# Attention with fp32 queries and projection, normalisation on ScalarE, corrections on GpSimd, and one form of softmax unit

## What was changed

The query and projection products become one plain fp32 matmul each in place of three fp32r ones, so the split of their weights, of `xt` and of `ot` goes. The normalisation moves from VectorE to ScalarE (GpSimd makes its shift). The queries' low part is now made by GpSimd from a full fp32 copy that ScalarE evicts as well. The projection bias, formerly a matmul, is added to the residual rows by GpSimd. `NARROW` becomes empty: all four units are shifted and summed on VectorE.

```diff
-    NARROW = (1,)
+    NARROW = ()
...
-        norm = Norm(core, name, ctx)
+        norm = Norm(core, name, ctx, on_act=True)
...
             def queries(b):
                 pe.wait_ge(xt_done, upto(b, 1))
-                if isinstance(b, int) and b == 0:
-                    pe.wait_ge(w_split, 2)
                 for m in range(KC):
                     for k in range(KC):
-                        last = split3(pe, c.ps[:, F_BANK, m * S:(m + 1) * S], [w[:, k, m * P:(m + 1) * P] for w in wq_s],
-                                      [x[:, k, :] for x in xt], k == 0, k == KC - 1)
+                        last = pe.matmul(c.ps[:, F_BANK, m * S:(m + 1) * S], wq[:, k, m * P:(m + 1) * P], xt[:, k, :],
+                                         start=k == 0, stop=k == KC - 1)
                 last.then_inc(q_banked, 1)
...
                     for m in range(KC):
-                        split3(pe, to, [x[:, m, t * P:(t + 1) * P] for x in ot], [w[:, m, :] for w in wo_s], m == 0, False)
-                    last = pe.matmul(to, c.ones_sq_r[:, :], bo_rows[:, :], start=False, stop=True)
+                        last = pe.matmul(to, ot[:, m, t * P:(t + 1) * P], wo[:, m, :], start=m == 0, stop=m == KC - 1)
...
@@ VectorE, step
-                if exists(e):
-                    o_low(e, 1)
...
-                if exists(g):
-                    norm.dve_xn(v, g, p, lambda v: v.wait_ge(norm.turned, upto(b, 1)))
...
-                if exists(g):
-                    x_low(g)
...
-                if exists(b):
-                    o_low(b, 0)
-                if exists(f):
                     sums(f, q, 2)
-                if exists(g):
-                    q_low(g, p)
...
@@ ScalarE, step
                     exps(f, q, 1)
                     place_values(f, q)
+                if exists(g):
+                    norm.act_xn(a, g, p, lambda a: a.wait_ge(norm.turned, upto(b, 1)))
...
                     for m in range(KC):
                         a.activation(qt[0][:, p, m, :], c.ps[:, F_BANK, m * S:(m + 1) * S], ACT.Identity,
                                      bias=bias_col[:, 0, m:m + 1]).then_inc(qt_hi_done, 1)
+                    if second(g, 1):
+                        a.wait_ge(qt_done, upto(f, 1))
+                    for m in range(KC):
+                        a.activation(q_full[:, m, :], c.ps[:, F_BANK, m * S:(m + 1) * S], ACT.Identity,
+                                     bias=bias_col[:, 0, m:m + 1]).then_inc(q_full_done, 1)
...
@@ GpSimd
+            def q_low(b, p):
+
+                g_.wait_ge(q_full_done, upto(b, KC))
+                if second(b):
+                    g_.wait_ge(scored, upto(b - 2, U))
+                g_.tensor_tensor(qt[1][:, p, :, :], q_full[:, :, :], qt[0][:, p, :, :].bitcast(F32), ALU.subtract).then_inc(qt_done, 1)
...
+            def add_bias(b):
+
+                if isinstance(b, int) and b == 0:
+                    g_.wait_ge(row_loaded, 16)
+                g_.wait_ge(norm.xn_done, upto(b, TB))
+                rows = c.x[:, bass.ds(b * TB, TB), :]
+                g_.tensor_tensor(rows, rows, bo_wide[:, :].unsqueeze(1).broadcast_to([P, TB, D]), ALU.add).then_inc(x_biased, 1)
...
                 if exists(g):
                     repeat(g, p)
+                if exists(g):
+                    add_bias(g)
                 if exists(f):
                     scale(f, q, 2)
+                if exists(g):
+                    q_low(g, p)
```

More of the change, by code:

```diff
@@ L878, in attention @@
         wq, wk, wv, wo = (core.w_att[:, i * KC * D:(i + 1) * KC * D].rearrange("p (k n) -> p k n", k=KC) for i in range(4))
-        bias_col, bo_row = c.att_bias_col[name], sb("bo_row", [1, D])
-        norm = Norm(core, name, ctx)
-        wq_s = [sb("wq_hi", [P, KC, D], F32R), sb("wq_lo", [P, KC, D], F32R)]
-        wo_s = [sb("wo_hi", [P, KC, D], F32R), sb("wo_lo", [P, KC, D], F32R)]
-        bo_rows = sb("bo_rows", [P, D], F32R)
+        bias_col, bo_wide = c.att_bias_col[name], sb("bo_wide", [P, D])
+        norm = Norm(core, name, ctx, on_act=True)
         kt = [sb("kt_hi", [P, KC, B * S2], F32R), sb("kt_lo", [P, KC, B * S2], F32R)]
@@ L887, in attention @@
         v13 = sb("v13", [HC * R13, 2, 2, P])
-        xt = [sb("xt_hi", [P, KC, S], F32R), sb("xt_lo", [P, KC, S], F32R)]
+        xt = sb("xt", [P, KC, S])
+        q_full = sb("q_full", [P, KC, S])
         qt = [sb("qt_hi", [P, 2, KC, S], F32R), sb("qt_lo", [P, 2, KC, S], F32R)]
@@ L898, in attention @@
         pt13 = sb("pt13", [HC * R13, 2, S])
-        ot = [sb("ot_hi", [P, KC, S], F32R), sb("ot_lo", [P, KC, S], F32R)]
+        ot = sb("ot", [P, KC, S])
         if masked:
             mask_i, mask_add = c.mask_i, sb("mask_add", [P, TB, S2], BF16)
-        bias_ready, row_loaded = sem("bias_ready"), sem("row_loaded")
+        mask_ready, row_loaded, x_biased = sem("mask_ready"), sem("row_loaded"), sem("x_biased")
         kt_banked, kt_hi_done, kt_done = sem("kt_banked"), sem("kt_hi_done"), sem("kt_done")
-        w_hi_done, w_split = sem("w_hi_done"), sem("w_split")
         v64_zero, rep_done, v_banked = sem("v64_zero"), sem("rep_done"), sem("v_banked")
         v64_done, v13_done = sem("v64_done"), sem("v13_done")
-        xt_hi_done, xt_done, q_banked = sem("xt_hi_done"), sem("xt_done"), sem("q_banked")
-        qt_hi_done, qt_done, ot_hi_done = sem("qt_hi_done"), sem("qt_done"), sem("ot_hi_done")
+        xt_done, q_banked = sem("xt_done"), sem("q_banked")
+        qt_hi_done, qt_done = sem("qt_hi_done"), sem("qt_done")
+        q_full_done = sem("q_full_done")
         k_diag_done = sem("k_diag_done")
@@ L931, in _ @@
         def _(sp):
-            sp.dma_start(bo_row[:, :], c.io[f"{name}_bias_row"]).then_inc(row_loaded, 16)
+            sp.dma_start(bo_wide[:, :], c.io[f"{name}_bias_row"].broadcast_to([P, D])).then_inc(row_loaded, 16)
             prefetch(sp)
@@ L953, in turn_x @@
                 if second(b, 1):
-                    pe.wait_ge(qt_done, upto(b - 1, KC))
+                    pe.wait_ge(q_full_done, upto(b - 1, KC))
                 norm.pe_turn(pe, b, p, F_BANK)
@@ L968, in scores @@
                 m, t = n // TB, n % TB
+                if masked and n == 0 and isinstance(b, int) and b == 0:
+                    pe.wait_ge(mask_ready, 1)
                 if n == 0:
-                    pe.wait_ge(qt_done, upto(b, KC))
+                    pe.wait_ge(qt_done, upto(b, 1))
                     pe.wait_ge(k_diag_done, upto(b, 2))
@@ L1043, in project @@
                 pe.wait_ge(ot_done, upto(b, KC))
-                if isinstance(b, int) and b == 0:
-                    pe.wait_ge(bias_ready, 4 if masked else 3)
                 for t in range(TB):
@@ L1095, in _ @@
             if masked:
[L1096 to L1105, removed]
+                v.tensor_scalar(mask_add[:, :, :], mask_i[:, :, :], 1.0, -1e30, ALU.is_equal, ALU.mult).then_inc(mask_ready, 1)
             def keys_low(w0, w1):
@@ L1113, in keys_low @@
                                            kt[0][:, m, cols].bitcast(F32), ALU.add, ALU.subtract).then_inc(kt_done, 1)
[L1115 to L1138, removed]
             def max_shift(b, p, n):
@@ L1185, in step @@
                     v.wait_ge(y_banked, upto(e, 1))
+                    v.wait_ge(x_biased, upto(e, 1))
                     rows = c.x[:, bass.ds(e * TB, TB), :]
@@ L1216, in _ @@
             a.wait_ge(*c.loaded[name])
-            for raw_w, (hi, _) in ((wq, wq_s), (wo, wo_s)):
-                a.activation(hi[:, :, :], raw_w, ACT.Copy).then_inc(w_hi_done, 1)
             def keys_high(w0, w1):
@@ L1268, in keep_o @@
                     a.wait_ge(y_banked, upto(b - 1, 1))
-                a.activation(ot[0][:, m, :], c.ps[:, O_BANK, m * S:(m + 1) * S], ACT.Identity,
-                             bias=bias_col[:, 2, m:m + 1]).then_inc(ot_hi_done, 1)
+                a.activation(ot[:, m, :], c.ps[:, O_BANK, m * S:(m + 1) * S], ACT.Identity,
+                             bias=bias_col[:, 2, m:m + 1]).then_inc(ot_done, 1)
             def step(b, p):
@@ L1291, in step @@
                         a.wait_ge(q_banked, upto(f, 1))
-                    a.activation(xt[0][:, :, :], c.ps[:, F_BANK, :].rearrange("p (k s) -> p k s", k=KC), ACT.Copy).then_inc(xt_hi_done, 1)
+                    a.activation(xt[:, :, :], c.ps[:, F_BANK, :].rearrange("p (k s) -> p k s", k=KC), ACT.Copy).then_inc(xt_done, 1)
                 if exists(b):
```

## What the kernel has to compute

```python
def _L1_xattn_ref(x_q, x_k, x_v, W_Q, b_Q, W_K, b_K, W_V, b_V, W_O, b_O):
    Q = (x_q @ W_Q + b_Q).reshape(B, L, H, dk).transpose(0, 2, 1, 3)
    K = (x_k @ W_K + b_K).reshape(B, S, H, dk).transpose(0, 2, 1, 3)
    V = (x_v @ W_V + b_V).reshape(B, S, H, dk).transpose(0, 2, 1, 3)
    scores = jnp.einsum('bhld,bhsd->bhls', Q, K) / jnp.sqrt(jnp.float32(dk))
    attn = jax.nn.softmax(scores, axis=-1)
    ctx = jnp.einsum('bhls,bhsd->bhld', attn, V)
    ctx = ctx.transpose(0, 2, 1, 3).reshape(B, L, H * dk)
    return ctx @ W_O + b_O
...
x = x + _L1_xattn_ref(_layernorm(x, axis=-1), ctx_1024, ctx_1024, L1_xattn_W_Q, ...)
```

## Baseline

| what | value |
|---|---|
| time, median of 3 runs | 2353.97 us (2353.08 to 2355.91) |
| the profiled execution | 2352.73 us, span 2350.9 us, mean granted clock 0.934 |
| busy over the span | TensorE 82%, VectorE 73%, ScalarE 48%, GpSimd 42% |
| the four eviction forms of L1, 620 to 780 us: `L_ot_lo`, `L_qt_lo`, `L_qt_hi`, `L_ot_hi` | 479, 479, 469 and 473 ns each, two of each in a batch |
| shift and sum of a wide unit on VectorE, same stretch | 800 and 785 ns |
| one exponential of the narrow unit on ScalarE, same stretch | 336 ns each, starts some 300 ns apart; one wide unit 713 ns |

### One profiled run, no edit

One profiled execution on the slowest core, in us unless ns is written; L12 is line 12 of the kernel. 1 busy time (PEld: TensorE's weight loads), 2 busy tenths in 40 slices (PEclk: granted clock), 3 DMA queues, 4 the chain that ended last, 5 costly groups with the idle time before them and its releaser, 6 DMA issues. The chain is left out here.

```text
span 2350.9 us, 45451 instructions
## 1 busy us (share of the span) xinstructions
PE 1924.0 (82%) x13714; PEld 1634.0 (70%) x13714; DVE 1716.2 (73%) x3976; ACT 1128.9 (48%) x2974; POOL 989.1 (42%) x1141
## 2 busy tenths in 40 slices
PE   3998557657888699999988999458889688888997
PEld 2776456645666499999975666358888466658996
DVE  1555899977999755556548888567777599977775
ACT  2332466654666533333325666333333366655554
POOL 0000122223666434444435565367776366642221
PEclk8999698887999899999999999769999899998998
DMA  5000000002000000000010000000000100000002
GB/s 170 1 0 18 1 1 0 0 1 68 1 0 0 18 1 1 0 0 0 0 38 1 0 0 0 19 1 0 0 0 1 36 1 0 0 1 1 0 0 72
DMA packets 27291, 26.60 MB, mean 11 GB/s; under 512 B 2545, under 2 KB 26437, under 8 KB 27205
## 3 DMA queue, kind: packets, MB, share of 16 engines
q1 hardware_dynamic: 27205, 25.54, 3.5%
HBM read 21.34 MB, written 4.19 MB: 11 GB/s over the span
## 5 line engine op out<-in xcount | busy, mean ns | idle before, releaser
L1346 POOL TENSOR_TENSOR L_prob<-L_raw,L_inv 128x512 f32<-128x512 f32 x192 | 204.4, 1064 | 292.2 <-DVE L_inv L1162 292.2
L1735 POOL TENSOR_TENSOR L1f_hid_lo<-L1f_hid,L1f_hid_hi 128x256 fp32r<-128x256 f32 x160 | 117.8, 741 | 221.3 <-ACT L1f_hid_hi L1696 221.3
L84 PE MATMUL ps<-L1f_xt_hi,L1f_w_hi 128*128 128x256 f32 x640 | 185.1, 289 | 0.3 <-DVE L1f_w_lo L1381 0.3
L1260 ACT ACTIVATE L_pt<-ps 128x512 f32<-128x512 f32 x192 | 114.7, 597 | 143.2 <-PE ps L999 139.1
L1690 ACT ACTIVATE L1f_gate<-ps 128x256 f32<-128x256 f32 x160 | 61.5, 384 | 250.8 <-PE ps L84 250.8
L84 PE MATMUL ps<-L1f_xt_hi,L1f_w_lo 128*128 128x256 f32 x640 | 180.9, 283 | 0.0
L84 PE MATMUL ps<-L1f_xt_lo,L1f_w_hi 128*128 128x256 f32 x640 | 180.9, 283 | 0.0
L1145 DVE TENSOR_REDUCE L_neg_max<-ps 128x8 f32<-128x616 f32 x192 | 152.5, 794 | 34.9 <-PE ps L983 33.8
L1614 DVE TENSOR_TENSOR L1f_hid<-L1f_gate,ps 128x256 f32<-128x256 f32 x160 | 67.2, 420 | 140.6 <-ACT L1f_gate L1690 140.6
L84 PE MATMUL ps<-L3f_xt_hi,L3f_w_hi 128*128 128x256 f32 x512 | 149.6, 292 | 5.5 <-DVE L3f_w_lo L1381 5.5
L1967 ACT ACTIVATE L3f_act<-ps,expert_b 128x256 f32<-128x256 f32 x256 | 107.3, 470 | 91.7 <-PE ps L84 90.7
(11 more groups left out here) (344 smaller groups left out, 6784.3 us busy)
## 6 DMA issues: line engine op xcount, KB each, us to landing
x_resid<-in_x SPq DMA_DIRECT2D x1, 4096.0 KB, 17.2
out_x<-x_resid SPq DMA_DIRECT2D x1, 4096.0 KB, 13.5
w_ffn<-in_w_t SPq DMA_DIRECT2D x2, 1024.0 KB, 8.9
w_ffn<-in_expert_w SPq DMA_DIRECT2D x2, 1024.0 KB, 6.5
ctx_t<-in_ctx_t SPq DMA_DIRECT2D x1, 1232.0 KB, 5.7
L0x_hq_tok<-in_ctx SPq DMA_DIRECT2D x1, 1232.0 KB
w_att<-in_W_qv SPq DMA_DIRECT2D x1, 1024.0 KB, 5.6
w_ffn<-in_experts_gate SPq DMA_DIRECT2D x2, 512.0 KB, 4.5
```

The lines of the kernel that those rows point to most:

```text
L84: last = pe.matmul(out, lhs[a], rhs[b], start=start and i == 0, stop=stop and i == 2)
L1260: a.activation(pt[:, m, :, t * P:(t + 1) * P], c.ps[:, PT_BANK + n % 2, :].rearrange("p (i s) -> p i s", i=NP), ACT.Copy).then_inc(pt_done, 1)
L1346: g_.tensor_tensor(prob[:, n, 0:HC * C64].rearrange("p (h s) -> p h s", s=C64), src[:, :, 0:C64], by.broadcast_to([P, HC, C64]), ALU.mult)
L1735: g.tensor_tensor(hid_s[1][:, r, :], hid[:, r, :], hid_s[0][:, r, :].bitcast(F32), ALU.subtract).then_inc(hid_lo_done, 1)
```

## Forecast, written ahead of the run

TensorE was to bound the kernel: 12.7 + 0.35 + 1.9 = 14.95 us a batch, 15.35 with other waits, so +0.85 us over 48 batches, 40 us, less some microseconds for weight splits: 2388 us, range 2330 to 2430.

## Timing with the edit

New time over old: 1.0532, so slower.

The changed kernel took 2478.68 us (median, 2476.74 to 2480.63) against 2353.52 us for the kernel before in the same comparison: ratio 1.0532, 95% interval 1.0513 to 1.0550. It is 125 us slower. The profiled execution has a span of 2475.3 us and a mean granted clock of 0.921.

What follows compares the result with a forecast made beforehand.

Steps and rivals of the forecast that it cites:

- VectorE's relief of 2.3 us a batch will not be had: Steady attention: VectorE's net relief, worth 110 us over 48 batches if it alone set the pace, is lost as TensorE takes over.
- the fp32 matmuls add 0.35 us of TensorE work in a batch: Query and projection products on TensorE: plain fp32 queries cost more, projection nearly even; +0.35 us a batch.
- A term put at nothing: the clock: TensorE's durations in the sum: no term for a lower granted clock, so its size was nothing.
- TensorE's other waits shrink, from 1.0 to 0.4 us a batch: TensorE's waits in attention other than for the queries' low part: some 0.4 us a batch left.
- scores wait about 1.1 us longer: Path from last query matmul to scores: second ScalarE eviction, 0.84 us, and GpSimd subtraction, 1.07 for 0.88; about 1.1 us longer.
- GpSimd's share stayed below TensorE's: GpSimd's load in steady attention: from 118 of 200 us, up about 2.3 us a batch, still below TensorE.
- the 14.5 that the prediction read from a count of eleven: Batch length in steady attention before the change: eleven batches in 160 us, about 14.5 us each.
- The strongest way to the other side: Attention: longer scores wait absorbed, TensorE's real work below its modelled busy time; batch 13.7 us, kernel 2316 us; faster given 0.24.

## Afterwards

### Why the prediction was wrong

The prediction said 2388 us (2330 to 2430), slower; the kernel took 2478.68. The side was right and the longer wait for the queries' low part was named, but the loss is three times the 40 us that it summed: it left out TensorE's clock, counted on other waits to shrink, and made that wait too short.

**The main cause of the 125 us** is that the queries' low part moved to GpSimd, behind a second eviction on ScalarE. With that part alone undone the kernel took 2374.2 us, 104 us less. TensorE's wait for the low part is 36.4 us before the change, 113.5 after it and 45.0 with the part undone. And the idle time lowers TensorE's clock: with the same 13,234 instructions it is busy 1978.7 us after the change and 1938.3 with the part undone, at a granted clock of 0.94 and 1.00 in the steady first attention. That the idle time does this, and not something else in the change, is shown by twelve matmuls of no use added in the hole: the clock went back to 1.00 with all of the change in place.

**Step: VectorE's relief of 2.3 us a batch will not be had, as TensorE takes over.** Right. (The terms of the relief add to 4.06 less 1.6, not 3.9; VectorE's busy time fell by 106 us, 2.2 a batch.) VectorE did hold up the kernel before: emptying `NARROW` alone, 1.6 us more for VectorE in a batch, cost 67 us, and covering TensorE's wait for the low part gained only 3. But with the fp32 products alone, which free VectorE of about 1.6 us, the time stayed (2357.5 us): TensorE, busy 141 of 160 us, was right behind it.

**Step: the fp32 matmuls add 0.35 us of TensorE work in a batch.** Right in kind, and small. At a granted clock of 1.00 the query product takes 1.67 us before and 1.89 as plain fp32, the projection 1.90 and 1.89: 0.22 us a batch. The 1.99 us from which the prediction took its figure are those of another product. TensorE's whole busy time with the low part undone, 1938.3 against 1924.0 us before, gives 14.3 us, 0.30 a batch; but such a difference is no finer than some 18 us, for in two kernels that differ in one order, both at 1.00 in the steady stretch, the same instructions were busy 1939.3 and 1921.1 us.

**A term put at nothing: the clock. This is the largest of the steps that failed.** The sum took every duration at the full clock and gave no reason. The 40 us of longer busy time, to within the 18 us just named, are as large as the whole loss that was forecast. In one batch of the first attention TensorE idled for 3.24 us and the projection behind it took 3.38 us in place of 1.89. Shorter waits cost clock too: with the second eviction kept but the low part made by VectorE from PSUM, waits of some 1.7 us came with a granted clock of 0.95, and that eviction of 0.73 us cost 55 us over 48 batches, roughly 35 as waiting and 25 as slower matmuls. Filling the hole with matmuls brought the clock back to 1.00, but only 18 us with it: the hole stayed, and it grew, for the subtraction now started 0.72 us after the copy on average, and not 0.37.

**Step: TensorE's other waits shrink, from 1.0 to 0.4 us a batch.** This failed too, some 30 us. Its wait for the normalised rows was 44.1 us in all before and 47.3 after, and that for the values' buffer 22.4 and 21.5. Moving the normalisation to ScalarE was taken to be free; alone on the kernel before it cost 65 us, because the narrow unit's eight instructions stood ahead of it there. With `NARROW` emptied as well, the two cost 15 us together.

**Step: scores wait about 1.1 us longer, since ScalarE evicts twice and GpSimd subtracts in 1.07 us.** The right mechanism, sized too small: 1.6 us a batch, 77 us in place of 53. From the last query matmul to the scores the path grew from 2.44 to 3.86 us (mean of 48 batches). Of these 1.42 us the second eviction is 0.72, where 0.84 was forecast. The subtraction took 1.26 us, 0.39 more than VectorE's pair, where 0.19 was forecast from a scaling of the same size. The queue in front of it on GpSimd, which the sum left out, is 0.29: the low part stands behind a bias addition of 1.27 us and a scaling of 1.05 and 0.37, and started up to 1.16 us after its copy, but in most batches GpSimd was done or nearly done with them. The prediction was content that GpSimd's share stayed below TensorE's, and a share does not tell this. Putting the low part ahead of those two, and nothing else, gave 31 us back: 14 of waiting and 20 of TensorE's busy time. Why the wait grew by some 9 us more than the path was not taken apart.

The Trainium skill ("GPSIMD Engine Reference", section "4.1 Engine selection") holds that an elementwise operation with two inputs belongs on VectorE, being about twice as slow on GpSimd. The trace agrees: 1.26 us on GpSimd against 0.69 for the same subtraction on VectorE with no GpSimd instruction beside it, and against 0.88 for the VectorE pair that it replaced.

The sum by what was measured: 77 us more waiting for the low part, 40 us of clock and 14 us of other TensorE work make 131 us, against a span that grew by 124. Within the three attentions, from the first query eviction to the last, TensorE is idle 77 us more and busy 52 us more; the rest of the program is 4 us shorter. (A batch took 15.0 us before the change, not the 14.5 that the prediction read from a count of eleven; its forecast is made of differences and does not hang on this.)

**The strongest way to the other side** (2316 us, if the relieved VectorE brings the softmax forward) was closed while the low part stood on GpSimd. With it on VectorE, and three orders changed (on TensorE a turn ahead of the scores and scores ahead of the value products, on ScalarE the normalisation ahead of placing the values), the other parts of the change do reach 2329.0 us, 1.1% under the kernel before.

### What to carry to other kernels

When a small operation moves to an engine with time to spare, add up its whole path, and not the engine's share: the copy that it needs (0.72 us here), the instructions that stand ahead of it when its input arrives (0.29 on average, over 1 at worst) and its own longer time there (1.26 for 0.88 us). Then see whose wait it ends. A single batch of a timeline can mislead: take the mean over all. When the waiting engine is TensorE, price the gap twice, as the gap and as matmuls at the lower clock behind it, and look at the granted clock of the steady stretch in every comparison. Parts of a change need not add: two parts that cost 67 and 65 us alone cost 15 together, since each emptied the queue in which the other's work stood.

### What the runs showed of the hardware that was not expected

VectorE's subtraction of 128x512 with both operands in SBUF took between 0.69 and 1.39 us in one run, and what GpSimd did beside it decides. In the nine batches with no GpSimd instruction beside it, it took 0.69 us. In 23 batches GpSimd's scaling of 128x512 ran during its first 0.33 to 0.84 us; it then took 0.87 to 1.39 us, ending some 0.55 us after that scaling each time, as if it had stood still meanwhile. The scaling kept its 1.05 us, but GpSimd's next product, of 128x104, took 0.81 to 0.83 in place of 0.37 us. The Trainium skill ("GPSIMD Engine Reference", section "1. Specifications") says that GpSimd shares its SBUF interfaces with VectorE, with contention where VectorE has two SBUF inputs; the trace agrees, with both VectorE's instruction and one of GpSimd's longer. VectorE's form with one operand in PSUM, 128x256, took 444 to 487 ns in every run that has it.

On GpSimd itself instructions of one size differ: the scaling of 128x512 takes 1.05 us, the subtraction and the bias addition of 128x512 take 1.26 and 1.27.
